# Cross-attention and a quantised FFN on one core: the order of the engines' work written anew, and one small copy issued from another queue

## The chip, the cores and the metric

The kernel runs on one core of a Trainium2 chip. The metric is the device time of one execution in microseconds. The engines of the core are named as in the profile: PE (TensorE, the matrix products), DVE (VectorE), ACT (ScalarE), POOL (GpSimd) and SP (SyncE, which here only issues DMAs). PEld is the loading of weights into PE.

## The reference

Batch 32, 56 queries and 1500 keys of width 128, 16 heads of width 8. Cut to what matters:

```python
def attention(query, key, mask, ...):          # query = layernorm(x), key = value = ctx
    q = split_heads(query @ Wq + bq)
    k = split_heads(key @ Wk + bk)
    v = split_heads(key @ Wv + bv)
    scores = einsum('bhqd,bhkd->bhqk', q, k) / sqrt(8)
    scores = where(mask == 0, -1e9, scores)
    out = einsum('bhqk,bhkd->bhqd', softmax(scores), v)
    return out.reshape(B, Sq, 128) @ Wo + bo

def ffn(x, w1, w2):                            # weights ternary, activations 8 bits wide
    h = gelu(quant_act(x) @ quant_weight(w1).T)
    return quant_act(h) @ quant_weight(w2).T

x = x + attention(layernorm(x), ctx, mask, ...)
x = x + ffn(layernorm(x), w1, w2)
```

## The kernel before

One step of the program works on one batch, and its loop holds two steps, an "even" and an "odd" one. I call one turn of the loop a pair; there are 14 of them, between a lead-in (the passes `open` and `lead`, and two first steps) and two last steps with a tail. Each step is a list of slots, written as a string (`EVEN`, `ODD`), and PE, ACT and DVE each walk the same list and do their own part of each slot. So the list sets the order on all three engines at once. The slots are:

- `S0` to `S23`: the scores of one chunk of 125 keys and one half of the heads. PE does two products into one of three score banks, ACT takes the exponential (line 613). `s0 s1 s2` do the first product of a score (line 768, with the keys in `keys2`), `f0 f1 f2` close it with the other one (line 763, with `keys1` and the row of shifts in `qry1`). PE may be three scores ahead of ACT.
- `P0` to `P2`: probabilities times values, 32 products each (line 806).
- `M0` to `M20`: the scores of the **next** batch in another layout, of which DVE takes the maximum (lines 719 and 976). `M9` to `M11` have two products. After them `neg` makes the negated maximum of each row, `R` transposes it on PE, DVE copies it to `shift` (line 981), and a DMA puts this row into `qry1` (line 399).
- `T0` to `T2`, `K0` to `K2`, `V0` to `V2`: the context transposed (lines 697 and 585), the keys (PE line 700, then ACT writes `k_hi` on line 599, then DVE writes `k_lo` on line 963 in the slots `k0` to `k2`), and the values (lines 704 and 603). T and K work two batches ahead, V one.
- `sum`, `some`, `F`, `bias`: the mask of the batch two ahead. `bias` writes the mask's bias into `keys1` (line 940) after all scores of this step are read.
- `D`, `O`, `H`, `G`, `U`, `Y`, with `own`, `rows`, `rows1` and `hid`: the normalisation of the output, and the FFN of the pair before.

All slots with a capital other than S and P go in turn through four PSUM banks: a slot waits on PE until the slot four places before it in this sequence has been taken by ACT or DVE.

SP issues the DMAs in its own order (`step` on lines 411 to 421): load the batch three ahead, store, `place_shift` (the row of shifts for the next batch), then `place_keys` for the batch two ahead. `place_keys` copies `k_hi` and `k_lo` within SBUF into `keys1` and `keys2`: seven copies. They wait for `k2` and for the last score of the step, since they overwrite what that step reads. `K0` of the next step waits on ACT until the last of these copies has landed (lines 596 to 598), as it overwrites `k_hi`. `q_blocks` on POOL builds `qry1` and `qry2`.

Of the kernel before, what the change touches and what calls it, by code (L numbers as in the profile page):

```python
# [48 lines left out]
         "k": 2, "sum": 2, "some": 2, "bias": 2, "neg": 1, "own": -1}  # L49
# [7 lines left out]
def order(text):  # L57
# [16 lines left out]
    s0 s1 own s2 T0 T1 f0 f1 M0 f2 M1 M2 M3 S3 H0 S4 S5 M4 S6 S7 M5 sum M6 M7 S8 S9 M8 T2 M9 K0 G0  # L74
    S10 k0 M10 M11 P0 hid M12 hid1 S11 D0 S12 K1 M13 k1 S13 S14 M14 K2 hid2 S15 S16 hid3 M15 S17 S18
    S19 k2 U0 M16 S20 S21 M17 S22 M18 M19 M20 neg P1 Y0 R0 S23 some bias V0 F0 V1 P2 V2
# [12 lines left out]
def ahead_only(base, ahead):  # L89
# [4 lines left out]
LEAD = "T0 T1 T2 " + " ".join(f"M{n}" for n in range(21)) + """ neg R sum some F K0 k0 K1 k1 K2 k2  # L94
    V0 V1 V2 bias"""
PASS = {
    "open": order("T0 T1 T2 X0 Q0 Q1 sum some F K0 k0 K1 k1 K2 k2 bias"),
    "lead": order(LEAD),
    "first_even": with_more(EVEN, {"s1": "norm1", "S5": "X1 norm2", "S7": "Q2", "S9": "Q3 abs", "S11": "B", "k1": "X2", "S21": "Q4", "S23": "Q5",
# [54 lines left out]
def xattn_ffn(nc, x, ctx_in, mask, wq, bq, wk, bk, wv, bv, wo, bo, w1, w2, out):  # L154
    es = ExitStack()
    with es:
# [146 lines left out]
        def batch(i, off=0):  # L303
            return 2 * i + off, i + off // 2, off % 2
# [57 lines left out]
        def _(sp):  # L362
# [32 lines left out]
            def place_shift(bt):  # L395

                b, k, p = bt
                sp.wait_ge(shift_ready, b + 1)
                sp.dma_start(qry1[ONE:ONE + 1, p, :, :].bitcast(F32), shift[:].bitcast(F32)).then_inc(shift_placed[p], 16)

# [40 lines left out]
            load(batch(0, 2))  # L441
            sp.wait_ge(halves_known, 1)
# [4 lines left out]
            place_shift(batch(0, 0))  # L447
            place_keys(batch(0, 1))
# [110 lines left out]
        def _(act):  # L559
# [561 lines left out]
```

## Time and profile before

| | |
|---|---|
| median of 3 executions | 1051.05 us (1050.35 to 1056.01) |
| the profiled execution | 1056.01 us |
| its span | 1054.2 us |
| granted TensorE clock, mean | 0.970 |
| PE busy | 971.6 us, 92% |
| DVE, ACT, POOL busy | 781.1, 641.9, 253.1 us |
| share of the 16 DMA engines | 50.1% by SP's queue |

The profiled execution is the longest of the three; the other two are some 5 us shorter. A PE that reads as busy need not be at full speed: the line PEclk of the page shows the granted clock. The table of stretches and the timelines, shown further down, tell more than the shares, because each loss sits in one place and comes back in every pair.

### The profile page before, as it was taken

How to read it: one execution, taken by the hardware profiler on the slowest of the kernel's cores; microseconds unless marked ns; L12 is line 12 of the kernel's file. 1: busy time of each engine (PE TensorE's matmuls, PEld its weight loads, DVE VectorE, ACT ScalarE, POOL GpSimd, SP SyncE). 2: the span in 40 equal slices, each digit the busy share in tenths (PEclk: the TensorE clock that was granted, in tenths of full speed). 3: DMA queues.
4: the chain of work that ended last, by engine and by line, in shares of the span. 5: the costliest groups of instructions: out<-in, count | busy, mean ns of one | idle time of the engine just before them, and what ended most of it. 6: DMA issues, size and time to landing. Idle time of an engine off the chain costs nothing.

```text
span 1054.2 us, 29489 instructions
## 1 busy us (share of the span) xinstructions
PE 971.6 (92%) x10188; PEld 769.9 (73%) x10188; DVE 781.1 (74%) x1796; ACT 641.9 (61%) x1176; POOL 253.1 (24%) x414
## 2 busy tenths in 40 slices
PE   4688999999999999999999999999999999999994
PEld 2366787878868687886878788686878868687772
DVE  4688687777868777786877778687777868777753
ACT  2165567566656656666665666576566656656562
POOL 6214121222202122221212222021222212122200
PEclk9799999999999999999999999999999999999997
DMA  5764345655535665544556555456655545564400
GB/s 135 162 144 101 76 117 139 142 125 118 120 92 122 142 140 126 119 119 102 120 135 139 126 118 120 94 120 142 140 126 120 121 99 122 132 141 104 102 4 6
DMA packets 74985, 123.09 MB, mean 117 GB/s; under 512 B 6016, under 2 KB 58960, under 8 KB 74960
## 3 DMA queue, kind: packets, MB, share of 16 engines
q1 hardware_dynamic: 73097, 121.58, 50.1%
q10 hardware_dynamic: 1863, 1.17, 0.4%
q8 instruction: 16, 0.26, 0.1%
q14 instruction: 9, 0.07, 0.0%
HBM read 37.22 MB, written 0.92 MB: 36 GB/s over the span
## 4 chain that ended last, share of the span: by engine, by line
PE 65%; DMA 11%; DVE 8%; SPq 7%; ACT 6%; issue 3%; ACTq 0%; DVEq 0%
PE ps_s L763 12%; PE ps_v L806 11%; PE ps_s L768 11%; PE ps_p L719 10%; DMA keys<-k_lo 10%; PE ps_p L700 8%; SPq L365 7%; PE ps_p L704 6%; DVE keys L940 2%; PE ps_p L697 2%; DVE seg_max L976 2%; ACT L592 2%; PE ps_p L712 1%; ACT probs L613 1%; PE ps_p L743 1%
## 5 line engine op out<-in xcount | busy, mean ns | idle before, releaser
L613 ACT ACTIVATE probs<-ps_s 125x448 f32<-125x448 f32 x768 | 377.1, 546 | 161.5 <-PE ps_v L806 79.0
L976 DVE TENSOR_REDUCE seg_max<-ps_p 128x1 f32<-128x500 f32 x672 | 423.2, 673 | 52.4 <-PE ps_p L719 41.1
L763 PE MATMUL ps_s<-qry,keys 121*125 121x448 f32 x768 | 309.8, 411 | 5.5 <-ACT probs L613 5.4
L768 PE MATMUL ps_s<-qry,keys 128*125 128x448 f32 x768 | 277.8, 375 | 0.0
L719 PE MATMUL ps_p<-keys,qry 120*128 120x500 f32 x576 | 217.3, 437 | 37.0 <-DVE k_lo L963 24.2
L763 PEld LDWEIGHTS ps_s<-qry,keys 121*125 121x125 f32 x768 | 144.1, 191 | 53.8 <-ACT probs L613 26.2
L529 POOL TENSOR_TENSOR q_hi<-q_flag,ones_f 64x56 fp32r<-64x56 f32 x64 | 19.1, 299 | 681.9 <-DVE q_flag L970 679.4
L806 PE MATMUL ps_v<-probs,vals 125*32 125x112 f32 x6144 | 167.1, 260 | 0.7 <-ACT probs L613 0.7
L768 PEld LDWEIGHTS ps_s<-qry,keys 128*125 128x125 f32 x768 | 143.8, 191 | 27.0 <-issue 10.3
L806 PEld LDWEIGHTS ps_v<-probs,vals 125*32 125x32 f32 x6144 | 143.9, 110 | 25.9 <-issue 17.9
L719 PEld LDWEIGHTS ps_p<-keys,qry 120*128 120x128 f32 x576 | 110.6, 195 | 69.8 <-DVE k_lo L963 27.6
L599 ACT ACTIVATE k_hi<-ps_p,bk_sb 128x500 fp32r<-128x500 f32 x96 | 65.2, 679 | 114.4 <-DMA keys<-k_lo 64.8
L963 DVE SCALAR_TENSOR_TENSOR k_lo<-ps_p,bk_sb,k_hi 128x500 fp32r<-128x500 f32 x96 | 70.4, 734 | 76.5 <-ACT k_hi L599 76.3
L603 ACT ACTIVATE vals<-ps_p 125x512 f32<-125x512 f32 x96 | 57.4, 598 | 93.1 <-PE ps_p L704 61.3
L700 PE MATMUL ps_p<-ctx_t,wk_sb 128*128 128x500 f32 x192 | 107.6, 649 | 0.3
L704 PE MATMUL ps_p<-wv_sb,ctx_t 128*125 128x128 f32 x768 | 99.8, 277 | 0.0
L704 PEld LDWEIGHTS ps_p<-wv_sb,ctx_t 128*125 128x125 f32 x768 | 93.4, 187 | 5.9 <-issue 3.0
L534 POOL TENSOR_TENSOR qry<-head_of_row,q_hi 64x448 fp32r<-64x448 f32 x64 | 72.6, 1135 | 36.6 <-PE ps_s L768 31.6
L541 POOL TENSOR_TENSOR qry<-head_of_row,q_lohi 128x448 fp32r<-128x448 f32 x64 | 74.9, 1170 | 5.0
L697 PE MATMUL ps_p<-ident,ctx_sb 125*128 125x125 f32 x384 | 55.8, 276 | 12.7 <-DMA ctx_sb<-in_ctx_dram 12.7
L585 ACT ACTIVATE ctx_t<-ps_p 128x500 f32<-128x500 f32 x96 | 54.4, 588 | 11.0 <-PE ps_p L697 10.8
L697 PEld LDWEIGHTS ps_p<-ident,ctx_sb 125*128 125x128 f32 x384 | 45.8, 144 | 20.8 <-issue 13.2
(123 smaller groups left out, 783.2 us busy)
## 6 DMA issues: line engine op xcount, KB each, us to landing
keys<-k_hi SPq DMA_DIRECT2D x128, 375.0 KB, 6.8
keys<-k_lo SPq DMA_DIRECT2D x64, 375.0 KB, 7.7
ctx_sb<-in_ctx_dram SPq DMA_DIRECT2D x31, 750.0 KB
keys<-keys SPq DMA_DIRECT2D x32, 328.1 KB
mask_sb<-in_mask_Bx1xSxS_ik_dram SPq DMA_DIRECT2D x31, 328.1 KB
out_dram<-x_rows SPq DMA_DIRECT2D x16, 56.0 KB, 1.6
ctx_sb<-in_ctx_dram ACTq DMA_DIRECT2D x1, 750.0 KB
x_rows<-in_x_dram SPq DMA_DIRECT2D x1, 672.0 KB, 9.8
```

The source lines that it names most:

```text
L365: return sp.dma_start(dst.bitcast(F32), src.bitcast(F32))
L534: put_q(pool.tensor_tensor(qry1[0:HR, p, h, :].rearrange("p (a q) -> p a q", a=HH), head_of_row[0:HR], heads_of(q_hi[:, h, :]), ALU.mult))
L541: put_q(pool.tensor_tensor(qry2[:, p, h, :].rearrange("p (a q) -> p a q", a=HH), head_of_row[:], heads_of(q_lohi[:, h, :]), ALU.mult))
L613: act.activation(probs[:, c % NP, h], ps_s[0:KC, j % NS, 0:HC], ACT.Exp).then_inc(exp_done, 1)
L697: mm = pe.transpose(bank[:, c * KC:(c + 1) * KC], ctx_sb[:, p, 4 * n + c, :], ident[0:KC, 0:KC])
L700: mm = pe.matmul(bank[:, 0:SEG], wk_sb[:], ctx_t[:, p, n * SEG:(n + 1) * SEG], start=True, stop=True)
L704: mm = pe.matmul(bank[0:KC, c * D:(c + 1) * D], ctx_t[:, p, at:at + KC], wv_sb[:], start=True, stop=True)
L719: mm = pe.matmul(bank[:, 0:SEG], qry1[0:ONE, p, h, cols], keys1[0:ONE, p, h, at], start=True, stop=True)
L763: return pe.matmul(ps_s[0:KC, (2 * c + h) % NS, 0:HC], keys1[0:ONE + 1, p, h, c * KC:(c + 1) * KC], qry1[0:ONE + 1, p, h, :], start=start, ...
L768: return pe.matmul(ps_s[0:KC, (2 * c + h) % NS, 0:HC], keys2[:, p, h, c * KC:(c + 1) * KC], qry2[:, p, h, :], start=start, stop=not start)
L806: mm = pe.matmul(ps_v[r:r + VT, col:col + PAIR], vals[:, c, t].rearrange("p a r -> p (a r)"), src, start=(c == 0 and t < 4), stop=(c == NC ...
L976: dve.tensor_reduce(seg_max[:, m, s:s + 1], bank[:, 0:SEG], AX.X, ALU.max)\
```

## The change

The strings `EVEN` and `ODD` are written anew. Nothing is computed differently; each slot does what it did, in another place. Besides:

- `place_shift` leaves SP. It is now a slot `shift` on ACT, which waits for the row of shifts and issues the same DMA from ACT's queue. SP's `step` has it no longer.
- In the pass `lead` the products K0 to K2 stand between the M's instead of behind them. `norm1` moves from the first step to the end of `open`, `norm2` from the first step to the end of `lead`.
- At the start SP no longer waits for the context of batch 0 before it goes on, it loads the rest of x before the context of batch 1, and it places the keys of batch 1 before it loads `wo_rows`.

```diff
 AHEAD = {"T": 2, "K": 2, "F": 2, "V": 1, "M": 1, "R": 1, "D": -1,
-         "k": 2, "sum": 2, "some": 2, "bias": 2, "neg": 1, "own": -1}
+         "k": 2, "sum": 2, "some": 2, "bias": 2, "neg": 1, "shift": 1, "own": -1}
...
 EVEN = order("""
-    own T0 s0 s1 s2 D0 f0 T1 f1 f2 M0 S3 M1 M2 S4 M3 M4 S5 S6 S7 M5 S8 sum M6 S9 M7 M8 O0 rows S10
...
+    own T0 s0 s1 f0 f1 S2 M0 D0 M1 S3 S4 T1 M2 S5 S6 M3 S7 M4 M5 S8 M6 S9 sum S10 S11 M7 M8 M9 K0 O0
+    rows P0 S12 k0 S13 k1 K1 V0 some S14 T2 M10 S15 rows1 S16 M11 K2 M12 k2 P1 S17 M13 M14 S18 S19
+    M15 S20 M16 M17 M18 S21 S22 M19 S23 M20 V1 F0 shift neg V2 bias R0 P2
...
 ODD = order("""
-    S10 k0 M10 M11 P0 hid M12 hid1 S11 D0 S12 K1 M13 k1 S13 S14 M14 K2 hid2 S15 S16 hid3 M15 S17 S18
...
+    T0 own T1 s0 H0 sum s1 M0 M1 M2 f0 f1 S2 M3 T2 M4 M5 S3 S4 S5 M6 M7 M8 S6 D0 S7 hid G0 S8 K0 P0
+    S9 M9 hid1 K1 S10 S11 k0 M10 k1 S12 M11 M12 S13 hid2 S14 M13 V0 K2 k2 M14 hid3 S15 S16 M15 S17
+    P1 some M16 U0 M17 F0 S18 S19 Y0 M18 S20 M19 S21 M20 S22 neg S23 V1 shift bias R0 P2 V2
...
-LEAD = "T0 T1 T2 " + " ".join(f"M{n}" for n in range(21)) + """ neg R sum some F K0 k0 K1 k1 K2 k2
-    V0 V1 V2 bias"""
+LEAD = ["T0 T1 T2 M0 M1 some F M2 M3 K0 M4 M5 k0 M6 M7 K1 M8 M9 k1 M10 M11 K2 M12 M13 k2",
+        "M14 M15 M16 M17 M18 M19 M20 neg R shift V0 V1 V2 bias norm2"]
 PASS = {
-    "open": order("T0 T1 T2 X0 Q0 Q1 sum some F K0 k0 K1 k1 K2 k2 bias"),
-    "lead": order(LEAD),
-    "first_even": with_more(EVEN, {"s1": "norm1", "S5": "X1 norm2", ...
+    "open": order("T0 T1 T2 X0 Q0 Q1 sum some F K0 k0 K1 k1 K2 k2 bias norm1"),
+    "lead": order("sum " + " ".join(LEAD)),
+    "first_even": with_more(EVEN, {"S5": "X1", ...
...
 (SP)
-                if loop or b + 1 < B:
-                    place_shift(later(bt, 1))
                 if loop or b + 2 < B:
                     place_keys(later(bt, 2))
...
-            sp.wait_ge(ctx_loaded[0], 16)
+            sp.dma_start(x_rows[:, 4:NT], x_groups[:, 4:NT]).then_inc(x_loaded[1], 16)
             load(batch(0, 1))
-            sp.dma_start(x_rows[:, 4:NT], x_groups[:, 4:NT]).then_inc(x_loaded[1], 16)
...
             load(batch(0, 2))
+            place_keys(batch(0, 1))
             sp.wait_ge(halves_known, 1)
...
-            place_shift(batch(0, 0))
-            place_keys(batch(0, 1))
...
 (ACT)
+            def place_shift(bt):
+                b, k, p = bt
+                act.wait_ge(shift_ready, b + 1)
+                act.dma_start(qry1[ONE:ONE + 1, p, :, :].bitcast(F32), shift[:].bitcast(F32))\
+                    .then_inc(shift_placed[p], 16)
...
+                    elif kind == "shift":
+                        place_shift(later(bt, 1))
```

Two places in the built program show the order. The first is PE in the odd half of the loop, from the product `K0` (L700 before, L699 now: lines after the removed ones are lower by a few) to the product that needs its PSUM bank again. Before:

```order
L700 MATMUL ps_p<-ctx_t,wk_sb 128x500
...
L750 MATMUL ps_p<-w1t,row_t 112x512
...
L763 MATMUL ps_s<-qry,keys 125x448
L768 MATMUL ps_s<-qry,keys 125x448
...
L712 MATMUL ps_p<-keys,qry_mid 128x500
L714 MATMUL ps_p<-keys,qry_mid 128x500
...
L712 MATMUL ps_p<-keys,qry_mid 128x500
L714 MATMUL ps_p<-keys,qry_mid 128x500
...
L806 MATMUL ps_v<-probs,vals 32x112 x32
L719 MATMUL ps_p<-keys,qry 128x500
```

The last row is `M12`, four bank slots after `K0` (`G0`, `M10`, `M11` stand between). In the changed kernel the slot four places after `K0` is `M11`, and PE has this ahead of it:

```order
L699 MATMUL ps_p<-ctx_t,wk_sb 128x500
...
L805 MATMUL ps_v<-probs,vals 32x112 x32
...
L711 MATMUL ps_p<-keys,qry_mid 128x500
L713 MATMUL ps_p<-keys,qry_mid 128x500
L699 MATMUL ps_p<-ctx_t,wk_sb 128x500
...
L711 MATMUL ps_p<-keys,qry_mid 128x500
L713 MATMUL ps_p<-keys,qry_mid 128x500
...
L762 MATMUL ps_s<-qry,keys 125x448
L767 MATMUL ps_s<-qry,keys 125x448
L711 MATMUL ps_p<-keys,qry_mid 128x500
```

Left out between these rows are three more scores (S9, S10, S11). The FFN's product (L750) has moved ahead of `K0`, and `K1` and four scores now stand between `K0` and the slot that needs its bank.

The second place is ACT where the even half ends and the odd half begins. Before:

```order
L603 ACTIVATE vals<-ps_p 125x32x16
...
L603 ACTIVATE vals<-ps_p 125x32x16
...
L585 ACTIVATE ctx_t<-ps_p 128x500
...
L585 ACTIVATE ctx_t<-ps_p 128x500
...
L613 ACTIVATE probs<-ps_s 125x448
```

and now:

```order
L593 ACTIVATE vals<-ps_p 125x32x16
L601 DMA qry<-shift 1x7x128
...
L593 ACTIVATE vals<-ps_p 125x32x16
...
L575 ACTIVATE ctx_t<-ps_p 128x500
...
L575 ACTIVATE ctx_t<-ps_p 128x500
...
L563 ACTIVATE mask_sum_junk,mask_sum<-mask_sb 56x1500
...
L610 ACTIVATE probs<-ps_s 125x448
```

The DMA of the shifts (with its wait) stands ahead of the last values and both transposed tiles, and the sum of the mask stands ahead of the first exponential of the odd step, where eight exponentials came first before.

## Rows read from the trace of the kernel before

**Rows 1.** Busy time by stretch: length, five engines, granted clock, DMA share, GB/s.

```profile
56.21:95.68 39.47, 33.48 (x328) 24.68 (x326) 32.90 (x101) 21.18 (x41) 7.36 (x13) 1.00 0.47 109
131.26:991.95 860.69, 828.13 (x8875) 665.34 (x8874) 658.61 (x1470) 557.60 (x1022) 204.40 (x336) 0.98 0.53 122
439.40:500.07 60.67, 58.29 (x637) 46.71 (x636) 46.83 (x105) 39.69 (x74) 14.64 (x25) 1.00 0.54 125
604.60:608.70 4.10, 3.79 (x10) 2.34 (x9) 3.60 (x9) 3.44 (x6) 0.00 (x0) 0.58 0.57 144
588.00:601.50 13.50, 13.50 (x153) 10.88 (x155) 10.31 (x22) 8.56 (x17) 4.57 (x5) 1.00 0.91 201
```

**Rows 2.** Who waited for whom: us in total, times, longest us.

```profile
PE ps_p L719 <- DVE k_lo L963: 24.2, 14, 1.8
PE ps_p L743 <- ACT wtern L592: 4.1, 13, 0.3
ACT k_hi L599 <- DMA keys<-k_lo: 64.8, 28, 3.3
```

**Rows 3.** PE's timeline in one pair: start, us, line, tiles, idle before.

```profile
586.03 0.37 PE L763 MATMUL ps_s<-qry,keys 121*125 121x448 f32 x1
...
586.44 1.91 PE L704 MATMUL ps_p<-wv_sb,ctx_t 128*125 128x128 f32 x16
588.28 1.74 PE L806 MATMUL ps_v<-probs,vals 125*32 125x112 f32 x64
...
590.74 1.07 PE L697 MATMUL ps_p<-ident,ctx_sb 125*128 125x125 f32 x8
...
597.13 0.39 PE L719 MATMUL ps_p<-keys,qry 120*128 120x500 f32 x1
597.36 0.59 PE L697 MATMUL ps_p<-ident,ctx_sb 125*128 125x125 f32 x4
...
598.25 1.00 PE L700 MATMUL ps_p<-ctx_t,wk_sb 128*128 128x500 f32 x2
...
604.21 0.50 PE L719 MATMUL ps_p<-keys,qry 120*128 120x500 f32 x1 [1.75 <-DVE k_lo L963]
```

**Rows 4.** ACT's timeline in the same pair.

```profile
602.61 0.68 ACT L599 ACTIVATE k_hi<-ps_p,bk_sb 128x500 fp32r<-128x500 f32 x1 [3.19 <-DMA keys<-k_lo]
```

**Rows 5.** SP's queue there; DMA rate in 40 slices of 585.7:587.3; an issue's landing.

```profile
585.81 0.79 SPq L399 DMA_DIRECT2D qry<-shift  x1
586.93 1.15 SPq L365 DMA_DIRECT2D keys<-k_hi  x2
...
GB/s 0 0 0 0 0 0 0 0 0 0 0 0 0 0 0 0 0 0 0 0 0 0 0 0 0 0 0 0 0 0 0 0 0 0 0 0 0 0 51 39
...
keys<-k_hi SPq DMA_DIRECT2D x1, 375.0 KB, 3.8
```

**Rows 6.** DVE's timeline: end of an even step, and the pass `lead`.

```profile
585.50 0.28 DVE L981 CAST shift<-ps_p 7x128 fp32r<-7x128 f32 x1 [0.84 <-PE ps_p L722]
...
586.78 1.84 DVE L940 TENSOR_SCALAR keys<-mask_sb 56x1500 fp32r<-56x1500 int32 x1
...
590.54 1.19 DVE L901 TENSOR_SCALAR row_q<-row_scaled 112x128 bf16<-112x128 f32 x1
...
35.03 12.39 DVE L976 TENSOR_REDUCE seg_max<-ps_p 128x1 f32<-128x500 f32 x21 [6.30 <-PE ps_p L719]
```

**Rows 7.** The lead-in: timelines of SP and DVE.

```profile
27.71 1.14 SPq L365 DMA_DIRECT2D keys<-k_hi  x2
...
57.07 0.88 DVE L847 BATCH_NORM_STATS2 xn_stat<-x_rows 112x6 f32<-112x128 f32 x4
...
61.82 3.01 DVE L976 TENSOR_REDUCE seg_max<-ps_p 128x1 f32<-128x500 f32 x5
```

**Rows 8.** Groups of instructions by line: busy us, mean ns of one, idle before.

```profile
L585 ACT ACTIVATE ctx_t<-ps_p 128x500 f32<-128x500 f32 x96 | 54.4, 588 | 11.0 <-PE ps_p L697 10.8
L573 ACT ACTIVATE mask_sum_junk<-mask_sb 56x1500 bf16<-56x1500 int32 x32 | 46.5, 1452 | 0.8
```

More of the change, by code:

```diff
@@ L66 @@
 EVEN = order("""
-    own T0 s0 s1 s2 D0 f0 T1 f1 f2 M0 S3 M1 M2 S4 M3 M4 S5 S6 S7 M5 S8 sum M6 S9 M7 M8 O0 rows S10
-    T2 M9 S11 k0 K0 S12 M10 S13 P0 M11 S14 M12 S15 M13 M14 S16 some P1 M15 M16 M17 M18 S17 F0 S18 K1
-    M19 S19 S20 k1 M20 neg V0 K2 R0 S21 S22 k2 bias S23 V1 V2 rows1 P2
+    own T0 s0 s1 f0 f1 S2 M0 D0 M1 S3 S4 T1 M2 S5 S6 M3 S7 M4 M5 S8 M6 S9 sum S10 S11 M7 M8 M9 K0 O0
+    rows P0 S12 k0 S13 k1 K1 V0 some S14 T2 M10 S15 rows1 S16 M11 K2 M12 k2 P1 S17 M13 M14 S18 S19
+    M15 S20 M16 M17 M18 S21 S22 M19 S23 M20 V1 F0 shift neg V2 bias R0 P2
 """)
 ODD = order("""
-    s0 s1 own s2 T0 T1 f0 f1 M0 f2 M1 M2 M3 S3 H0 S4 S5 M4 S6 S7 M5 sum M6 M7 S8 S9 M8 T2 M9 K0 G0
-    S10 k0 M10 M11 P0 hid M12 hid1 S11 D0 S12 K1 M13 k1 S13 S14 M14 K2 hid2 S15 S16 hid3 M15 S17 S18
-    S19 k2 U0 M16 S20 S21 M17 S22 M18 M19 M20 neg P1 Y0 R0 S23 some bias V0 F0 V1 P2 V2
+    T0 own T1 s0 H0 sum s1 M0 M1 M2 f0 f1 S2 M3 T2 M4 M5 S3 S4 S5 M6 M7 M8 S6 D0 S7 hid G0 S8 K0 P0
+    S9 M9 hid1 K1 S10 S11 k0 M10 k1 S12 M11 M12 S13 hid2 S14 M13 V0 K2 k2 M14 hid3 S15 S16 M15 S17
+    P1 some M16 U0 M17 F0 S18 S19 Y0 M18 S20 M19 S21 M20 S22 neg S23 V1 shift bias R0 P2 V2
 """)
@@ L91, in ahead_only @@
     return [slot for slot in base if AHEAD.get(slot[0], 0) in ahead]
-LEAD = "T0 T1 T2 " + " ".join(f"M{n}" for n in range(21)) + """ neg R sum some F K0 k0 K1 k1 K2 k2
-    V0 V1 V2 bias"""
+LEAD = ["T0 T1 T2 M0 M1 some F M2 M3 K0 M4 M5 k0 M6 M7 K1 M8 M9 k1 M10 M11 K2 M12 M13 k2",
+        "M14 M15 M16 M17 M18 M19 M20 neg R shift V0 V1 V2 bias norm2"]
 PASS = {
-    "open": order("T0 T1 T2 X0 Q0 Q1 sum some F K0 k0 K1 k1 K2 k2 bias"),
-    "lead": order(LEAD),
-    "first_even": with_more(EVEN, {"s1": "norm1", "S5": "X1 norm2", "S7": "Q2", "S9": "Q3 abs", "S11": "B", "k1": "X2", "S21": "Q4", "S23": "Q5",
+    "open": order("T0 T1 T2 X0 Q0 Q1 sum some F K0 k0 K1 k1 K2 k2 bias norm1"),
+    "lead": order("sum " + " ".join(LEAD)),
+    "first_even": with_more(EVEN, {"S5": "X1", "S7": "Q2", "S9": "Q3 abs", "S11": "B", "k1": "X2", "S21": "Q4", "S23": "Q5",
                              "M20": "Z"}, ahead=(0, 1, 2)),
@@ L393, in place_keys @@
                     copy(keys2[HR:128, p, h, :], k_lo[HR * h:HR * (h + 1), :]).then_inc(keys2_placed[p], 16)
[L395 to L399, printed above, removed]
             def store(bt):
```

## The prediction, made before the changed kernel was run

> **What bounds the kernel now.** I read the busy shares first, then the stretches of the loop, then the list of waits, and last the timelines of one pair on PE, ACT, SP and DVE. The 14 pairs of the loop take 860.69 us, 61.48 us each, and PE is busy for 828.13 of it [rows 1]. So PE bounds the loop, and only what PE loses there counts. What it loses stands in two places.
>
> The first is one wait in each odd step: PE stands 1.75 us before `M12`, for DVE's `k_lo` [rows 2, 3], and 0.3 us for the GELU on ACT [rows 2]. The chain behind the 1.75 us begins at SP. `place_keys` starts at 586.93, 0.3 us after the last score of the even step (586.03 plus two products, 586.6) [rows 3, 5]. The engines are then 0.91 busy for 13.5 us [rows 1], so the length of this burst is set by its bytes. It has landed when ACT can write `k_hi`, at 602.61 after a wait of 3.19 us [rows 4], 15.7 us after its start and 16.0 after that score. `k_lo` follows and frees the bank for `M12` at 604.21.
>
> The second is the clock. After the wait the granted clock falls for a stretch: 0.58 on average over the 4.1 us from 604.60 [rows 1], that is time at 1.2 instead of 2.4 GHz. A pair in which it doesn't fall takes 60.67 us [rows 1], so it costs 61.48 - 60.67 = 0.81 us a pair on average. A pair without either loss would take 60.67 - 1.75 - 0.31 = 58.6 us. The most that the change can bring in the loop is 2.9 x 14 = 40 us.
>
> **The change, part by part.** Prices on PE come from the starts of neighbouring rows [rows 3]: a score 0.41 (586.03 to 586.44), an M 0.23 (597.13 to 597.36; twice that for M9 to M11), two V's 1.84, a P 1.7, two T's 0.83, a K 0.84 (both halves of 598.25).
>
> *K0 in the odd step.* From the last score of the even step PE now has M20, V1, F, V2, R, P2 (4.2 us), then the odd list up to `S8` (7.2) and `K0` (0.84): 12.2 us. `M11`, which needs the bank of `K0`, stands behind P0, four scores, M9, M10 and K1: 1.7 + 1.64 + 0.92 + 0.84 = 5.1, so PE is there after 17.3 us. The burst starts at the same place as before and has the same bytes, so it lands after 16.0; `k_hi` 0.68, `k_lo` 0.74 and two hops make 17.5. Of 1.75 us 0.2 stay. PE's `S12` also needs an exponential that stands behind `k_hi` on ACT, ready after 17.2 where PE comes at 16.9. Both vanish if PE is held up earlier in the step, as it is below. The GELU now stands ahead of the waiting `k_hi`, so its 0.31 goes too. In the even step the same count gives 18.2 against 17.5. Gain: 1.75 + 0.31, and the clock's 0.81, since I see no wait of that size left to bring it down.
>
> *The row of shifts, even to odd.* This is the price. On DVE `rows1` now stands among the maxima, 3.1 us (from 588.62 to 591.73, its last row) that lay behind them before [rows 6]. I count DVE from `k1` on, which is bound to the burst: eleven maxima of 0.59 (12.39/21), `rows1`, two small groups, `k2`, `F`, `neg`. That brings `neg` to 1.7 us after the last score. Then comes `bias`, 1.84 [rows 6], now **ahead** of the copy to `shift` (0.28), where it stood behind it. So the row is ready after 4.1 us; before, it was ready at 585.8, ahead of the last score. Before, its DMA was issued at 585.81 and its packets moved at 587.2, the last slices of that row, 1.5 us to landing [rows 5]. Now the copies of the keys are in flight. The burst has 440 rows of 1500 float32 (six copies of 64 partitions, one of 56) on 16 engines, 27.5 each in 13.5 us, 0.49 us a row. An estimate of one such row on top gives 2.1 us, so it lands at 6.2. PE wants it for `f0` after 4.2 + two T's 0.83 + s0, s1, H and three M's 1.1 = 6.1. Also on ACT: the wait for the row, its issue (0.79 on SP [rows 5]), then V2, T0 and T1 at 0.6 [rows 8], done at 5.5, 6.1 and 6.7. `H0` wants the bank of V2 at 5.2, `M2` that of T1 at 5.9. So PE is late by 0.4 and then 0.4 more, 0.8 in all. The sum of the mask (1.45 + 0.18 [rows 8]) follows ahead of the first exponential, which is done at about 8.8, when PE comes to `S3` at 8.8: no more loss, but no cover either. I take 0.8; the bounds are 0 (DVE not late, ready after 3) and 2.5 (issue and row each 0.9 later).
>
> *The row of shifts, odd to even.* Here `neg` is done 0.4 after the last score, `bias` and the copy at 2.6, landing 4.7; PE wants it after V1, R, P2, V2, T0, s0, s1 = 4.6. ACT has V2 still ahead only when the issue is over. I take 0.3, bounds 0 and 1.5.
>
> On this the Trainium skill speaks against the change. "DMA: Bandwidth & Descriptors", section "Issuing engines are not separate DMA queues", says that copies issued from different engines run on the same 16 DMA engines and interleave, so that ACT's queue saves issue time and nothing else. By that the sum stays as it is, since SP's issue was not what PE waited for.
>
> *Loop:* 58.6 + 0.8 + 0.3 = 59.7, so 1.78 x 14 = **25 us less**.
>
> *The start.* `norm1`, 4.75 us of DVE (57.07 to 61.82 [rows 7]), falls into DVE's idle 6.30 before its first maximum [rows 6]. But `K0` of `lead` now waits on ACT for the first burst, 27.71 + 15.7 = 43.4 [rows 7], while DVE has done what stands before `k0` by 38.5. From 43.4: 1.4 for `k_hi` and `k_lo`, 15 maxima 8.9, two more `k_lo` 1.5, R 0.8, three V's 2.8: step 0 starts at 58.7 instead of 56.2, 2.5 later. Step 0 has 39.47 - 33.48 = 6.0 us of idle PE [rows 1], about what the two norms take from DVE; some 1.5 stays, as `norm2`, `bias` and the folding of `bo` hold the first maximum until 63. That gives 4.5 back. The first odd step loses its stall like the others, 1.8. The earlier loads only start SP's queue 7 us sooner; what they take from the context of batch 0 I put at nothing (cover gone: 1.5 us later). Start: 3.8 us less, bounds 9 less and 5 more. The last two steps have no K and stay, plus or minus 1.
>
> *Sum:* 1056.0 - 25 - 3.8 = 1027 against the profiled execution. Its fellows were 5 us shorter, probably by fewer falls of the clock (0.81 is a mean); without the falls the new kernel has no such luck to gain. I take 1025.
>
> **Rivals.**
>
> *The waits at the step's border are covered.* If the row is ready 1 us sooner, the pair is 58.6 us: 40 less in the loop, some 6 at the start, about 1008. For it: DVE has 46.8 of 60.67 us busy. Against: the count above leaves DVE no slack just there.
>
> *New waits take the place.* If DVE's backlog and ACT's late T's cost 2.9 us a pair together, the loop is as before: 1048 to 1055. For it: both borders have their upper bounds summing to 4.0, and `rows1` among the maxima.
>
> *Slower: the row of shifts is stuck behind the keys.* Place: the DMA engines, just after `shift`. If each engine first serves nine key rows, a third of its share of the burst, before it turns to ACT's queue, that is 9 x 0.49 = 4.4 us. The row lands 5.9 after it is ready, PE waits 10.0 - 6.1 and 8.5 - 4.6, 7.8 us a pair, and the clock falls with it: 58.6 + 7.8 + 0.8 = 67.2, 80 us more, about 1130. It decides from where the landing costs over 1.5 us more than I assume at both borders together. Against: no row shows two queues at work at once with such packets, so nothing excludes it. In the same page of the Trainium skill, section "Queues, rings and completion order", an engine changes queues only after a whole packet of about 9 to 17 descriptors; by its figures the estimate would be 4.4 to 8.3 us. In this trace each row of a copy counts as a packet of its own, and that is why I give it little.
>
> *The change doesn't do what it says:* the orders shown above exclude that for K0, since five slots' more work stands there.
>
> **How the numbers follow.** Forecast (1012 to 1040) 0.56, covered borders 0.16, waits in the old one's place 0.17, slower by the row 0.11. Of the third case a third is still faster by over 0.5% (5 us, about what can be told from no change), half is within, the rest slower. So faster 0.78, same 0.08, slower 0.14. The range that leaves out 2 in 10 is 1005 to 1048.
>
> **What would show it.** In the new profile: no wait of an M for `k_lo` in the odd step, and ACT's wait for the keys still there, about as long (step 1). PE's idle before the scores' closing product (`f0`), with a DMA `qry<-shift` as releaser, up to 0.8 in the even and 0.3 in the odd step's end. A clock of 1.00 in all pairs. DVE's first maximum near 63 us and step 0 starting near 58.7. If pairs take 61 us or more, the borders are mis-sized; if over 65, the row of shifts lands late.

## The result, and the profile after

The changed kernel took **1085.47 us** (median of 4 runs, 1077.10 to 1098.39) against 1053.53 us (1050.35 to 1057.42) of the kernel before on the same chip: a ratio of 1.0268, 95% interval 1.0215 to 1.0322. The execution of 1098.39 us was in a slower state; over the twelve others on record, by which the ratio and the differences below go, the median is 1081.4 us. The forecast was 1025 us and the range ended at 1048, so it was wrong in sign. The waits that it wanted gone are gone; two others, which it put at 1.1 us a pair together, take 3. They stand at the borders, where one step's scores end and the next step's begin.

The profiled execution took 1079.08 us, with a span of 1077.4 against 1054.2. The stretches of the changed kernel, with the columns of [rows 1]: length, busy us of PE, PEld, DVE, ACT and POOL, granted clock, DMA share, GB/s.

```profile
0.00:65.13 65.13, 30.68 (x100) 19.86 (x100) 39.56 (x111) 13.30 (x21) 28.28 (x53) 0.82 0.61 142
65.13:142.20 77.07, 66.60 (x659) 52.29 (x657) 52.35 (x113) 41.56 (x79) 19.88 (x25) 0.96 0.43 101
142.20:1013.89 871.69, 823.34 (x8872) 672.10 (x8873) 632.77 (x1470) 565.30 (x1021) 214.83 (x336) 0.99 0.52 120
421.46:482.91 61.45, 58.16 (x634) 47.47 (x634) 45.23 (x106) 40.33 (x73) 15.38 (x25) 1.00 0.53 123
761.09:824.53 63.44, 59.71 (x634) 48.77 (x634) 45.24 (x105) 40.44 (x73) 15.34 (x24) 0.97 0.52 120
698.05:702.15 4.10, 4.10 (x17) 3.64 (x18) 2.31 (x4) 2.50 (x5) 0.00 (x0) 0.69 1.03 222
1013.89:1077.40 63.51, 46.55 (x561) 37.16 (x561) 32.87 (x103) 30.31 (x56) 0.00 (x0) 0.88 0.11 26
```

The first, second, third and last row make up the span. They stand against 56.21, 75.05, 860.69 and 62.25 us before [rows 1]: 8.9 us more ahead of step 0, 2.0 in the two first steps, 11.0 in the loop, 1.3 behind it, 23.2 in all. (The loop's mark is the first closing product of a pair here, 0.8 us later in a step than the mark of before, so 0.8 of the 2.0 belongs to the end, which by this mark is 2.1 longer.) A pair takes 871.69/14 = 62.26 us against 61.48.

PE's waits of the changed kernel over the whole span (us in total, times, longest), and ACT's one for the keys:

```profile
PE ps_s L762 <- DMA qry<-shift: 46.3, 30, 3.5
PE ps_p L696 <- DMA ctx_sb<-in_ctx_dram: 15.6, 1, 15.6
PE ps_p L706 <- DVE some_diag L949: 5.8, 2, 4.6
PE ps_p L718 <- DVE k_lo L962: 5.1, 2, 3.5
PE ps_p L696 <- DVE seg_max L975: 4.3, 1, 4.3
ACT k_hi L589 <- DMA keys<-k_lo: 13.2, 1, 13.2
```

Against [rows 2]: the 14 waits for `k_lo` (24.2 us) are down to two, both in the lead-in, the wait for the GELU has left the list, and ACT's 28 waits for the keys are one. In their place stands the row of shifts, 30 times. Of the 46.3 us 42.4 fall on 28 borders, those from 142.20 on without the last one of the loop. Of these 3.5 end at 142.20, ahead of the loop's stretch, and 2.6 end with it; so 41.5 lie inside, 3.0 us a pair.

One border on the timeline of the changed kernel (odd to even; start, us, engine, line, tiles; in brackets the idle time before):

```profile
629.18 0.37 PE L767 MATMUL ps_s<-qry,keys 128*125 128x448 f32 x1
...
629.58 1.12 SPq L365 DMA_DIRECT2D keys<-k_hi  x2
629.68 0.94 DVE L939 TENSOR_SCALAR keys<-mask_sb 56x1500 fp32r<-56x1500 int32 x1
630.65 0.28 DVE L980 CAST shift<-ps_p 7x128 fp32r<-7x128 f32 x1
630.74 1.41 SPq L365 DMA_DIRECT2D keys<-keys  x1
630.96 0.73 ACTq L601 DMA_DIRECT2D qry<-shift  x1
...
636.13 0.88 PE L762 MATMUL ps_s<-qry,keys 121*125 121x448 f32 x3 [2.03 <-DMA qry<-shift]
```

The first row is the last product of the last score. DVE wasn't late: the row is cast at 630.93, 1.4 us after that product and after SP's first copy of the keys. ACT issues it at once. PE has it at 636.13, **5.2 us after the issue**. In the kernel before its packets had ended 1.5 us after the issue [rows 5], and the last count of its semaphore, which PE waits for, came at 1.9 by the trace's semaphore events; here that count comes at 5.1. The even to odd border:

```profile
598.13 0.38 PE L767 MATMUL ps_s<-qry,keys 128*125 128x448 f32 x1
...
598.54 1.12 SPq L365 DMA_DIRECT2D keys<-k_hi  x2
...
601.54 0.28 DVE L980 CAST shift<-ps_p 7x128 fp32r<-7x128 f32 x1
601.85 0.74 ACTq L601 DMA_DIRECT2D qry<-shift  x1
...
606.14 0.88 PE L762 MATMUL ps_s<-qry,keys 121*125 121x448 f32 x3 [0.58 <-DMA qry<-shift]
```

What the DMA engines did in between, from two stretches of the changed kernel, 630.96 to 633.80 and 633.80 to 635.60 (queue: packets, MB, share of the 16 engines' time; q1 is SP's queue, q10 ACT's):

```profile
DMA packets 118, 0.61 MB, mean 216 GB/s; under 512 B 16, under 2 KB 16, under 8 KB 118
q1 hardware_dynamic: 118, 0.61, 99.3%
...
q1 hardware_dynamic: 74, 0.35, 85.6%
q10 hardware_dynamic: 14, 0.00, 1.1%
```

In the first 2.84 us after the issue the engines are full of the keys' rows (102 packets of 6000 bytes, 6.4 to an engine, and 16 of 4 bytes) and no packet of the row of shifts has moved. All of q10's come in the next stretch.

### The profile page after: what moved, and what is told of

Read it like the earlier page. It is cut to its first block, busy times and chain, and to the rows that moved or that the text cites. A ratio compares the mean times of both kernels' runs of the same rounds, so it can differ in the third digit from the quotient of the medians.

```text
span 1077.4 us, 29461 instructions
## 1 busy us (share of the span) xinstructions
PE 967.2 (90%) x10188; PEld 781.4 (73%) x10188; DVE 757.5 (70%) x1796; ACT 650.5 (60%) x1176; POOL 263.0 (24%) x414
## 4 chain that ended last, share of the span: by engine, by line
PE 77%; DMA 15%; DVE 3%; ACT 2%; issue 2%; SPq 1%; DVEq 0%; ACTq 0%
PE ps_s L762 17%; PE ps_s L767 14%; DMA qry<-shift 13%; PE ps_p L718 12%; PE ps_v L805 10%; PE ps_p L699 8%; PE ps_p L703 7%; PE ps_p L696 2%; PE ps_p L711 2%; PE ps_p L713 2%; DMA ctx_sb<-in_ctx_dram 1%; PE ps_p L727 1%; DVE seg_max L975 1%; PE ps_p L742 1%; SPq L365 1%
## 5 line engine op out<-in xcount | busy, mean ns | idle before, releaser
L975 DVE TENSOR_REDUCE seg_max<-ps_p 128x1 f32<-128x500 f32 x672 | 427.6, 674 | 160.9 <-PE ps_p L718 135.0
L610 ACT ACTIVATE probs<-ps_s 125x448 f32<-125x448 f32 x768 | 385.8, 544 | 228.1 <-PE ps_s L767 163.9
L762 PE MATMUL ps_s<-qry,keys 121*125 121x448 f32 x768 | 300.0, 404 | 47.4 <-DMA qry<-shift 46.3
L767 PE MATMUL ps_s<-qry,keys 128*125 128x448 f32 x768 | 284.9, 377 | 0.0
L718 PE MATMUL ps_p<-keys,qry 120*128 120x500 f32 x576 | 228.3, 444 | 16.3 <-POOL qry L524 6.8
L805 PEld LDWEIGHTS ps_v<-probs,vals 125*32 125x32 f32 x6144 | 144.0, 110 | 35.5 <-issue 33.1
L703 PEld LDWEIGHTS ps_p<-wv_sb,ctx_t 128*125 128x125 f32 x768 | 98.3, 192 | 12.4 <-issue 9.5
L703 PE MATMUL ps_p<-wv_sb,ctx_t 128*125 128x128 f32 x768 | 104.7, 281 | 0.0
L699 PE MATMUL ps_p<-ctx_t,wk_sb 128*128 128x500 f32 x192 | 97.7, 592 | 0.0
L524 POOL TENSOR_TENSOR qry<-head_of_row,q_hi 64x448 fp32r<-64x448 f32 x64 | 84.1, 1313 | 7.9 <-PE ps_s L767 2.9
L696 PE MATMUL ps_p<-ident,ctx_sb 125*128 125x125 f32 x384 | 58.0, 284 | 20.8 <-DMA ctx_sb<-in_ctx_dram 15.6
```

The lines of the kernel that those rows point to most:

```text
L524: put_q(pool.tensor_tensor(qry1[0:HR, p, h, :].rearrange("p (a q) -> p a q", a=HH), head_of_row[0:HR], heads_of(q_hi[:, h, :]), ALU.mult))
L696: mm = pe.transpose(bank[:, c * KC:(c + 1) * KC], ctx_sb[:, p, 4 * n + c, :], ident[0:KC, 0:KC])
L699: mm = pe.matmul(bank[:, 0:SEG], wk_sb[:], ctx_t[:, p, n * SEG:(n + 1) * SEG], start=True, stop=True)
L703: mm = pe.matmul(bank[0:KC, c * D:(c + 1) * D], ctx_t[:, p, at:at + KC], wv_sb[:], start=True, stop=True)
L718: mm = pe.matmul(bank[:, 0:SEG], qry1[0:ONE, p, h, cols], keys1[0:ONE, p, h, at], start=True, stop=True)
L762: return pe.matmul(ps_s[0:KC, (2 * c + h) % NS, 0:HC], keys1[0:ONE + 1, p, h, c * KC:(c + 1) * KC], qry1[0:ONE + 1, p, h, :], start=start, ...
```

## The experiments

Eleven kernels ran, each beside the kernel before, whose medians there were 1054.18 to 1055.30 us.

**Which theory.** A: the row of shifts lands late because its issue now comes behind the keys' copies. B: DVE or ACT is late at the border, or ACT's queue is slow by itself. C, for the rest: the changed start costs by itself (some of the expectations give their theories other letters).

### The queue alone

The kernel before, with only `place_shift` moved to ACT:

```diff
-                    place_shift(later(bt, 1))        (SP)
+    ... neg V0 K2 R0 shift S21 ...                   (EVEN)
+    ... Y0 R0 shift S23 ...                          (ODD; ACT issues at slot shift)
```

> The kernel before, with nothing changed but the row of shifts issued from ACT's queue right behind R instead of from SP's. There the row is ready before the last score, so no copy of keys is in flight. Theory A (only the burst makes it late): within 0.5% of the kernel before, no wait for the row. Theory B (ACT's queue itself is slow, 4 to 5 us): still no wait for the row, as 5 us lie between, but ACT is held 0.8 us more in each step and the time rises by 5 us or more.

Measured: 1057.38 us, ratio 1.0033 (1.0009 to 1.0057). With the old order the row is issued before the keys' copies move, and over the loop its last packet ends 1.47 us after the issue at both borders. Its trace, the issue on ACT and what moved between 587.76 and 589.40:

```profile
587.76 0.74 ACTq L608 DMA_DIRECT2D qry<-shift  x1
...
q10 hardware_dynamic: 14, 0.00, 1.2%
```

ACT's queue is as quick as SP's was, on idle engines. The whole kernel is some 3 us longer (6 at the interval's end), but not in its loop: from 136.19 to 993.45 us that takes 857.3 us, where the same stretch of the kernel before, between first closing products, takes 860.7. So B's part about the queue falls.

### The row back on SP, ahead of the keys

```diff
                     store(bt)
+                if loop or b + 1 < B:
+                    place_shift(later(bt, 1))
                 if loop or b + 2 < B:
                     place_keys(later(bt, 2))
-                    elif kind == "shift":
+                    elif kind == "shift" and how == "lead":
```

> The changed kernel, with the row of shifts of every step put back on SP's queue ahead of the copies of the keys (only the row of batch 0 stays on ACT). Theory A (the row lands late because it is issued while the keys' copies hold the DMA engines; 4 to 5 us from issue to use against 1.5 before): the wait for the row falls from 46 us in all to under 8, pairs go from 62.3 to about 60.3 us, since the copies of the keys now start about 1.5 us later and some 1 us of wait for k_lo comes back; about 27 us less than the changed kernel. Theory B (the row is ready late on DVE, behind the mask's bias, and its queue does not matter): the wait stays within a fifth of 46 us and the time within 5 us of the changed kernel.

Measured: 1109.85 us, ratio 1.0539 (1.0482 to 1.0597): a miss, 28 us **above** the changed kernel where 27 below were expected. Its waits, SP's queue at one border, and its loop:

```profile
PE ps_p L726 <- DMA keys<-k_hi: 50.1, 17, 4.1
PE ps_p L726 <- POOL qry L539: 15.5, 13, 1.2
...
584.65 0.79 SPq L399 DMA_DIRECT2D qry<-shift  x1
585.65 1.14 SPq L365 DMA_DIRECT2D keys<-k_hi  x2
...
136.01:1041.15 905.14, 845.08 (x8873) 690.59 (x8872) 629.81 (x1470) 561.66 (x1022) 214.54 (x336) 0.95 0.50 116
```

The row lands 1.5 us after its issue again, and PE no longer waits for it. But SP stands before its issue until the row is cast, and the keys' copies behind it, which need nothing of it, start late. In the new order PE wants the first of these keys for `M0` right after the border, so it waits for them, up to 4.1 us. At one even to odd border the last score ends at 612.77 and the keys' copies start at 617.23, 4.5 us later, where the changed kernel starts them at once. The granted clock falls with these waits, to 0.95 over the loop. Both ends are tight: in this order the keys' copies can't stand behind the row in one queue.

### R and the shift slot ahead of `bias`

```diff
-    M15 S20 M16 M17 M18 S21 S22 M19 S23 M20 V1 F0 shift neg V2 bias R0 P2
+    M15 S20 M16 M17 M18 S21 S22 M19 S23 M20 neg V1 F0 R0 shift V2 bias P2
-    P1 some M16 U0 M17 F0 S18 S19 Y0 M18 S20 M19 S21 M20 S22 neg S23 V1 shift bias R0 P2 V2
+    P1 some M16 U0 M17 F0 S18 S19 Y0 M18 S20 M19 S21 M20 S22 neg S23 R0 V1 shift bias P2 V2
```

> The changed kernel, with R (and the copy to shift) ahead of the mask's bias in both strings; the queue stays ACT's, and the keys' copies still start first. Theory A (contention): the row is ready 0.3 to 1.1 us sooner, but still lands in the middle of the burst: the wait falls by at most 15 us, the time by 5 to 15 us. Theory B (ready late): the bias is 0.94 to 1.03 us in both halves, so the wait for the row falls by 28 us or more and with it the time.

Measured: 1050.30 us, ratio 0.9970 (0.9938 to 1.0001), 31 us below the changed kernel for `R`, `shift` and, in the even string, `neg` moved by a few places. Its loop, and its wait for the row in the loop:

```profile
140.38:986.40 846.02, 813.81 (x8873) 665.90 (x8873) 634.72 (x1470) 564.47 (x1021) 213.64 (x336) 1.00 0.54 124
...
PE ps_s L762 <- DMA qry<-shift: 16.4, 14, 2.2
```

The wait falls from 42.4 to 16.4 us and is left at one border only, the odd to even one. That is 26 us less, where theory A had 15 at most and B 28 or more, so this run decides nothing between them. What A had left out is SP's third copy, which waits for `bias`. With `bias` behind R it starts 2.1 us after SP's first copy (557.50, 559.57) instead of 1.2 (629.58, 630.74), and so behind the row. The row is issued 1.4 us after SP's first copy at this border in both kernels, and its last packet ends 3.6 us after the issue instead of 4.6 (medians).

A pair takes 60.43 us, and PE's busy time falls by 9.5 us. The granted clock, 1.00 in the row above, falls in one pair of 14, for 3.4 us in the first, behind a wait of 2.2 us. In the changed kernel it falls in six.

### The keys' bytes taken away

```diff
-                    copy(keys1[0:HR, p, h, :], k_hi[HR * h:HR * (h + 1), :])
+                    copy(keys1[0:n, p, h, :], k_hi[HR * h:HR * h + n, :])      (n = 1 in the loop)
```

and so for all seven copies (`keys_cut`), or for the four of `keys2` (`keys2_cut`). Both leave most of the keys out, so they are for timing only.

> The changed kernel, but in the loop each of the seven copies of the next keys moves one row instead of 56 or 64 (it leaves the rest of the keys out), so the same number of transfers is issued by SP at the same places and almost nothing is in the DMA engines. In the changed kernel the row of shifts has its first packet 2.5 us (even to odd) and 3.1 us (odd to even) after ScalarE issues it and its last ends at 3.0 and 4.6 us; with the kernel before's order and the same queue it was 1.4 and 1.5 us. Theory A (the row stands behind the packets of the keys, which now are issued first): last packet within 1.8 us of the issue at both borders, PE's wait for it falls from 46 us in all to under 8 us, a pair takes 60 us instead of 62.3, so 1040 to 1052 us. Theory B (the row is late by what stands before it on ScalarE or by the issuing of seven transfers at once, not by their bytes): packets still come 2.5 to 3 us after the issue, the wait stays over 30 us, 1070 to 1080 us.

> The changed kernel, but in the loop only the four copies of the second key tile move one row each (the rest of that tile is left out); the three of the first tile, the ones issued right before the row of shifts, are whole. Theory A1 (the row stands behind the copies that were issued ahead of it, which are two of the first tile): first packet still about 3 us after the issue at the odd to even border, PE's wait for the row 30 to 46 us in all, 1062 to 1080 us. Theory A2 (it shares the DMA engines with everything that is issued for the batch, also with what is issued after it): last packet within 3 us, wait under 20 us, 1048 to 1060 us.

Measured: 1024.04 us (ratio 0.9716, 0.9681 to 0.9751) for the first and 1067.47 us (1.0160, 1.0103 to 1.0216) for the second. The first one's loop, its issue of the row at one border, what moved from 605.62 to 607.20, and PE's wait for the row; then that wait in the second:

```profile
141.53:960.94 819.41, 809.29 (x8873) 667.54 (x8873) 629.90 (x1470) 563.28 (x1021) 215.70 (x336) 1.00 0.17 45
...
605.62 0.73 ACTq L602 DMA_DIRECT2D qry<-shift  x1
...
q10 hardware_dynamic: 14, 0.00, 1.2%
...
PE ps_s L763 <- DMA qry<-shift: 7.8, 4, 3.5
```

```profile
PE ps_s L762 <- DMA qry<-shift: 44.6, 30, 3.9
```

With as many transfers issued at the same slots but almost no bytes in them, the row's last packet ends 1.5 us after the issue and the wait is gone inside the loop. So it is the bytes in the engines, not DVE, ACT or the number of issues: A holds. And it is the bytes issued ahead of the row, since with the first tile's three copies whole and the others cut the wait stays. `keys2_cut` is still 14 us faster than the changed kernel. Its clock falls in one pair of 14 although its waits are as long, which is most of the difference of the loops (861.8 against 871.7 us). The loop of `keys_cut`, 58.53 us a pair, is a lower bound for the new order with the row in time, as nothing else waits for the keys' bytes there either; theory A had 60.

### One slot more, and the start on SP

```diff
-    ... S22 neg S23 R0 V1 shift bias P2 V2        (row_first)
+    ... S22 neg S23 R0 shift V1 bias P2 V2
-    "first_odd": with_more(ODD, {"s1": "norm3", ...
+    "first_odd": with_more(ODD, {"M5": "norm3", ...
+            sp.wait_ge(ctx_loaded[0], 16)         (and context of batch 1 ahead of x, as before)
```

> row_first with three edits: the row's issue one place ahead of the copy of values on ScalarE at the odd to even border (there the issue came at 558.89, 0.67 us after the row was cast), SP's wait for batch 0's context ahead of the next loads as in the kernel before, and the normalisation of the third group of the first odd step moved behind the sixth maximum. Theory (each wait read in the trace of row_first goes by itself): wait for the row in the loop from 1.14 to about 0.5 us a pair (9 us less in all), context at 12.5 instead of 15.5 us (3 less if nothing takes its place), wait of 4.8 us for seg_max in step 1 gone (3 to 4 less): 1034 to 1042 us. Rival (the queue's delay and VectorE take back what is removed): 1045 to 1051 us.

`best3` is this with the second tile's copies held until the row has landed:

```diff
+                if not isinstance(b, int) or b > 1:
+                    wait(sp, shift_placed[1 - p], 16 * (k + p))
                 for h in range(2):
                     copy(keys2[0:HR, p, h, :], k_hi[HR * h:HR * (h + 1), :])...
```

> best2, and SP issues the four copies of the second key tile only after the row of shifts has landed. Theory A2 (the row shares the engines with all of the batch's copies): its last packet at the odd to even border comes 0.5 to 1 us sooner and no wait is left, 2 to 8 us less than best2. Theory A1 (only what is issued ahead of it counts): the row lands when it did, and the second tile's copies come some 2 us later each, hidden: within 2 us of best2. Third way: ScalarE's k_hi waits for the later copies: 5 us or more above best2.

Measured: 1034.05 us (ratio 0.9808, 0.9774 to 0.9843) and 1035.83 us (0.9821, 0.9780 to 0.9861). The loop of `best2`, and the wait for the row from 145.6 to 975 us, which is the one that ends at 145.48, on the loop's first border:

```profile
145.48:975.70 830.22, 812.65 (x8873) 666.21 (x8873) 634.72 (x1470) 564.62 (x1021) 214.01 (x336) 1.00 0.55 126
...
PE ps_s L763 <- DMA qry<-shift: 2.5, 1, 2.5
```

No wait for the row is left at the borders between the pairs. Its last packet ends 2.5 us (even to odd) and 3.1 us (odd to even) after the issue, where the changed kernel has 3.0 and 4.6, and the row is issued 2.1 and 0.7 us after SP's first copy instead of 3.3 and 1.4. So it comes sooner and meets fewer of the keys' rows. A pair takes 59.30 us. Holding the later copies back changes nothing, as A says of what is issued behind the row. The start didn't gain: the loop begins at 145.48, 5 us later than in `row_first` (142.22 in `best3`, which has the same start; the profiled execution of `best2` was its longest). PE has its context sooner (13.1 instead of 15.3 us), but its first maximum product comes at 36.50 instead of 32.72, and the moved `norm3` only shifted its wait to the FFN's weights (3.8 us for `w1t` at 113.9).

### The start

`start_before` is the changed kernel with the old lead-in and SP start (`norm1` and `norm2` back in the first even step); `before_new_lead` is the kernel before with the new ones.

```diff
-LEAD = ["T0 T1 T2 M0 M1 some F M2 M3 K0 ...                     (start_before; the reverse in before_new_lead)
+LEAD = "T0 T1 T2 " + " ".join(f"M{n}" for n in range(21)) + """ neg R shift sum some F K0 ...
```

> The changed kernel, with the old lead-in: SP waits for the context of batch 0, loads the rest of x after the context of batch 1, and the passes open, lead and first_even have the norms and K's where they stood. The strings of the loop and the queue of the row are the changed ones. Theory A (the new lead-in costs by itself): the first score of the first looped pair comes 7 to 9 us sooner (130 to 132 instead of 138.3), the time falls by 7 to 9 us. Theory B (the lead-in is late only because of the new strings): it falls by under 3.

> The kernel before with the changed kernel's lead-in and start alone (maxima of batch 0 among the keys of batch 1, two normalisations moved ahead of the first step, x ahead of batch 1's context, keys of batch 1 placed earlier); strings and queue of the row as before. Theory A (the changed start costs by itself): step 0 begins at 63 to 66 instead of 56.2, the first looped pair at 136 to 142 instead of 131.3, and the kernel takes 5 to 10 us more than before: 1058 to 1065 us. Theory B (the new lead saves in steps 0 and 1 what it costs ahead of them, and the loss came of the new strings in those steps): first looped pair at 129 to 134 us, within 3 us of before.

Measured: 1087.43 us (ratio 1.0326, 1.0273 to 1.0379) and 1065.20 us (1.0111, 1.0074 to 1.0149). The first is a miss: step 0 began at 58.98 instead of 65.13, but the loop at 143.95, later than in the changed kernel. The new even string has its first maxima right after the border, and the two normalisations that went back among them probably took the gain away: PE has waits of 2.7 us (for `seg_max`) and 1.9 us there that the changed kernel lacks, while the whole way from step 0 to the loop is 8 us longer. The second is as C expected: it has the changed kernel's late step 0 (65.21) and ends 11 us behind before. Up to 6.6 us of that is a wait for the row of batch 0, which I had put behind the keys of batch 1 on SP; the changed kernel has no such wait there, so the 11 us are an upper bound.

`best4` is `best2` with the old lead-in and start, and the old even string for the first step only:

```diff
+FIRST_EVEN = order("""   (the kernel before's EVEN, with R0 shift for R0) ...
-    "first_even": with_more(EVEN, {"S5": "X1", ...
+    "first_even": with_more(FIRST_EVEN, {"s1": "norm1", "S5": "X1 norm2", ...
-    "first_odd": with_more(ODD, {"M5": "norm3", "S5": "W0", "S7": "W1", ...
+    "first_odd": with_more(ODD, {"S5": "W0", "S7": "W1 norm3", ...
```

> best2 with the kernel before's lead-in, its start on SP, and its even string (with the row's issue on ScalarE behind R) for the first even step alone; the third group is normalised behind slot S7 of the first odd step. Theory (what start_before lost in the first step came of the two normalisations in the new string, whose first maxima come early; in the old string they cost nothing): step 0 begins near 58 us, step 1 near 97, the first looped pair near 134 to 136 instead of 145.5, the loop's pair stays at 59.0: 1022 to 1029 us. Rival (the loss belongs to the first odd step or to the keys' late placing): the first looped pair begins at 141 or later, 1031 us or more.

Measured: **1027.98 us** (1027.73 to 1030.88), ratio 0.9760 (0.9724 to 0.9796): faster than both kernels. Its way to step 0, and its loop:

```profile
0.00:61.13 61.13, 28.51 (x99) 16.72 (x100) 30.47 (x66) 13.30 (x21) 27.36 (x53) 0.80 0.61 130
136.40:964.38 827.98, 811.16 (x8873) 664.06 (x8872) 634.91 (x1470) 564.82 (x1022) 214.94 (x338) 1.00 0.55 127
```

The loop begins at 136.40, just outside the 134 to 136 expected, and step 0 began 3 us later than I wrote. The last kernel takes SP's wait for batch 0's context away again:

```diff
-            sp.wait_ge(ctx_loaded[0], 16)
-            load(batch(0, 1))
             sp.dma_start(x_rows[:, 4:NT], x_groups[:, 4:NT]).then_inc(x_loaded[1], 16)
+            load(batch(0, 1))
```

> best4 with the changed kernel's start on SP in one respect: no wait for the context of batch 0, and the rest of x loaded ahead of the context of batch 1. In the traces so far PE's first maximum product of batch 0 starts at 34.23 us in the kernel before, at 36.50 in best2 and 36.31 in best4 (both with the wait), and at 33.06 and 32.72 in the changed kernel and row_first (both without it), although their context comes 2 to 3 us later. Theory C (the wait delays the loads of weights and x behind it, and these then run beside the first copies of the keys, which delays them): first maximum product near 33, step 0 at 58 instead of 61.1, 2 to 4 us less than best4, so 1024 to 1026 us. Rival (the 2 us between the chips or runs, not the order of the loads): within 1.5 us of 1028.

Measured: **1026.74 us** (1023.68 to 1028.65), ratio 0.9730 (0.9704 to 0.9756). PE's first maximum product in `best5`, then in `best4`:

```profile
32.76 4.36 PE L725 MATMUL ps_p<-keys,qry 120*128 120x500 f32 x9 [4.09 <-DMA keys<-k_hi]
```

```profile
36.31 4.46 PE L726 MATMUL ps_p<-keys,qry 120*128 120x500 f32 x9 [10.98 <-issue]
```

Here the theory holds for the start itself. In all seven traces without the wait the first maximum product stands at 32.4 to 33.1 us, in all six with it at 33.5 to 37.2. Here it is 3.5 us earlier, and step 0 at 57.71 instead of 61.13, though the context lands later (15.33 against 12.59). By the loop only 1.6 us of it are left (134.83 against 136.40). The medians are 1.2 us apart, from different chips, and the two intervals overlap, so no gain of the whole is shown.

## Why the prediction was wrong

**The step that failed: the landing of the row of shifts.** I worked it out as the old 1.5 us and one row of keys, 0.49: 2.1 us. Measured from the cast to PE's product it is 5.2 us at the odd to even border and 4.3 at the other. The rest of the border's count stood or erred the other way. PE wanted the row at 636.13 - 2.03 = 634.10, 4.6 us after the last score (629.18 + 0.37); predicted 4.6. The row was cast 1.4 us after that score; predicted 2.6. At the other border it was cast at 3.3 us (predicted 4.1), and PE wanted it at 7.1 (predicted 6.1). So DVE was less late than I had it, as `bias` took 0.94 and 1.03 us instead of 1.84, and PE no earlier. What was mis-sized is the queueing: 6.4 key rows to an engine moved in the first 2.84 us, without a packet of the row. On idle engines its first packet came after 1.4 us, so the last 1.4 of the 2.84 are extra, some 3.2 rows where I had one. The rest of the delay lies behind the first packet: the row's packets move one by one among the keys' (some 1.5 us at this border), and the semaphore follows them later than on idle engines. Its last count came 5.1 and 4.2 us after the issue instead of 1.9 each, 5.5 us more at both borders together. I had allowed 1.2, and counted from the last packet instead of from the semaphore, which left out another 0.4 a border.

The rival "stuck behind the keys" named this, and said that it decides from 1.5 us more than assumed. The excess was 5.3 us. Part of it was covered, since DVE was early and PE late, and 3.0 us a pair reached PE; 7.8 were in the rival's sum. I gave it 0.11 because no row showed two queues at work with such packets. A cause that nothing in the trace bounds deserved more, and its small form, a few rows deep, wasn't counted at all. That each row of a copy counts as a packet, my ground for giving it little, said nothing of how many go first. The Trainium skill ("DMA: Bandwidth & Descriptors", section "Queues, rings and completion order") says that an engine serves one queue for a whole packet of about 9 to 17 descriptors before it turns to another. The trace shows a delay of that kind but shorter, some three rows to the first packet. The other section that I cited, "Issuing engines are not separate DMA queues", agrees with the runs: the row on ACT's queue shares the engines with SP's copies, and the place of its issue decides, not the queue.

**`K0` and the old wait: right for PE, wrong for ACT.** No M waits for `k_lo` in the loop, nor a product for the GELU. The floor of the new order was put at 58.6 us a pair; `keys_cut` has 58.53, and 58.2 in its twelve inner pairs, and `best4`, with the keys whole, 59.1 in its inner ones. ACT's wait for the keys was to stay, about as long, and has gone: the borders' waits come before it, and ACT has other work until the keys are there.

**The clock: failed.** I saw "no wait of that size left". The odd to even border's waits are of that size. Eight of the 14 pairs have no fall and take 61.3 to 62.0 us (the row of 61.45 shows such a stretch), six have one and take 62.8 to 63.6 (the row of 63.44), with the granted clock at 0.69 over the 4.1 us from 698.05. In the kernel before ten of 14 had one. The eight take 61.6 on average, so the falls cost 62.26 - 61.6 = 0.7 us a pair, most of the 0.81 that I had counted as won. The pair is then the 58.5 of `keys_cut`, 3.1 more, mostly waits for the row, and 0.7 from the clock.

**The start: failed.** Predicted 3.8 us less, measured 10.1 more to the same point (8.9 ahead of step 0, 1.2 in the first two steps). The lead-in of the changed kernel on PE and ACT:

```profile
38.34 0.23 PE L706 MATMUL ps_p<-some_diag,ones_bf 56*128 56x56 bf16 x1 [4.59 <-DVE some_diag L949]
...
46.14 0.78 PE L718 MATMUL ps_p<-keys,qry 120*128 120x500 f32 x1 [3.52 <-DVE k_lo L962]
46.72 1.87 PE L699 MATMUL ps_p<-ctx_t,wk_sb 128*128 128x500 f32 x2
...
55.05 2.34 PE L718 MATMUL ps_p<-keys,qry 120*128 120x500 f32 x6 [1.55 <-DVE k_lo L962]
...
44.63 0.68 ACT L589 ACTIVATE k_hi<-ps_p,bk_sb 128x500 fp32r<-128x500 f32 x1 [13.15 <-DMA keys<-k_lo]
```

The context of batch 0 came at 15.6 us, 2.9 later than in the kernel before, where I had put that at nothing. It cost nothing in the end, as the first maximum product came no later. Two rows of the kernel before:

```profile
PE ps_p L697 <- DMA ctx_sb<-in_ctx_dram: 12.7, 1, 12.7
...
34.23 4.58 PE L719 MATMUL ps_p<-keys,qry 120*128 120x500 f32 x9 [6.69 <-DMA keys<-k_hi]
```

The first maximum product stood at 34.23 there and stands at 33.06 in the changed kernel, as the loads behind the context no longer run beside the keys (`best5` shows the same the other way round). So SP's start brought 1.2 us between these two traces, and the lead-in's own order lost ten: from that product to step 0 it is 32.1 us instead of 22.0. The wait for `K0`'s keys ended at 44.63, where I had 43.4, nearly right. Behind it I counted DVE's work alone, with PE ready. From there to step 0 it was 20.5 us instead of my 15.3. M, K and `k_lo` now hand over to each other, with waits of 3.5 and 1.6 us (the 4.6 us for `some_diag`, behind `norm1` on DVE, lie ahead of 44.63), and many of the products run at 1.2 GHz: two halves of a K take 1.87 us where a pair at full clock shows 1.00 [rows 3]. The three V's alone, counted at 2.8 us, take 5.3, at a granted clock of 0.52; in the kernel before they took 2.8 at 1.00. And the first steps gave back nearly nothing. `norm3`, which the change doesn't move, now stands right ahead of the first maxima of the first odd step, where PE waits 4.3 us for `seg_max`, and the row of shifts is 3.5 us late at its end.

## What to carry to other kernels

- Before a small transfer with a near deadline is moved, look at what is in flight when it is issued. Here it took 1.9 us on idle engines, to the last count of its semaphore, and 4 to 5 behind copies of 375 KB. Issuing it some slots earlier, and one of the copies later, took 25.7 us from the loop (`row_first`), and issuing it one slot earlier still 15.8 more (`best2`); putting it ahead of the large copies in their own queue cost 28 in all.
- A wait that goes from one place can come back at another, and with it the clock's fall. Here falls were left where waits of two or three microseconds were left.
- A lead-in built from loop strings changes with the strings. The one step that has extra work may keep the old order.

## What the runs showed that I had not expected

- A row of 3.5 KB issued behind copies of 375 KB moved its first packet after 2.5 to 3.1 us, against 1.4 us on idle engines (medians over the loop's borders of the changed kernel and of `old_order_act`); its last packet followed 0.5 us later at one border and 1.6 at the other. The semaphore's last count came 1.2 and 0.8 us behind the last data packet there, against 0.4 on idle engines. How an engine chooses between the queues isn't settled by these runs.
- In the new order waits of some 1 us for the row at the odd to even borders (`row_first`) left the granted clock at 1.00 in 13 pairs. With 2.0 to 2.8 us there and about 0.6 at the other border it fell in six pairs of 14 (the changed kernel), but with the same waits in one of 14 in `keys2_cut`. The first pair of the loop is more regular: it opens behind a wait of 2.2 to 3.9 us in `row_first`, `best2`, `best5`, `keys_cut`, `keys2_cut`, `start_before` and the changed kernel, and the clock fell in it in all seven; in `best3` and `best4`, without the wait, it didn't. So the wait has a part in it, and what else decides isn't settled.
